# A vision tower's second attention: rows of tokens, with the head layout made in DRAM

## The edit

The projection takes tokens as rows: the turned tokens are the stationary operand and the weights stream through, 512 and 256 columns wide. Queries, keys and values then stand as rows of tokens; they are stored to DRAM as they are and loaded again in the layout of heads, in pieces of 16 numbers. The same is done, the other way, with the results. Scores are taken for pairs of heads: 32 rows of queries against keys that are repeated twice under a mask, in four row groups of the array, each with a bank of its own. The sum of the probabilities comes from the columns of ones beside the values, as in the first attention, and the division follows the value matmul. The loops over tiles are unrolled, with projection two tiles ahead of scores, and the final rows two behind. The weighted sum of gathered expert rows moves in part to ScalarE from the fourth tile on. The scatter and gather take 113 rows of a tile instead of 128. In the expert stage SyncE's order of loads is changed, and the down weights come in one transfer instead of three.

```diff
             def load_down(e, u):
-                sp.dma_start(dn_w[u][:, 0, :], dram["dn_w"][bass.ds(e, 1), 0:P, :].rearrange("o p n -> (o p) n")
+                sp.dma_start(dn_w[u][:], dram["dn_w"][bass.ds(e, 1), :, :, :].rearrange("o p k n -> (o p) k n")
                              ).then_inc(dn_loaded[u], 16)
-                for lo in (0, P - F0B):
-                    sp.dma_start(dn_w[u][lo:lo + F0B, 1, :],
-                                 dram["dn_w"][bass.ds(e, 1), P:F0, :].rearrange("o p n -> (o p) n")
-                                 ).then_inc(dn_loaded[u], 16)
...
                 next_rows(k + 4, k)
+                next_gate_up(k + 4, k)
                 next_down(k + 2, k)
-                next_gate_up(k + 4, k)
             with sp.Fori(0, E0 // 2 - 3) as i:
                 for u in range(2):
+                    next_rows(i * 2 + u + 6, u)
                     store_results(i * 2 + u, u)
-                    next_rows(i * 2 + u + 6, u)
+                    next_gate_up(i * 2 + u + 6, u)
                     next_down(i * 2 + u + 4, u)
-                    next_gate_up(i * 2 + u + 6, u)
             for k in range(E0 - 4, E0):
                 store_results(k - 2, k % 2)
...
+            def store_qkv(t):
+                sp.wait_ge(qkv_ready, t + 1)
+                sp.dma_start(qkv_flat[t].rearrange("n i (q f) -> (i q) n f", f=D),
+                             qkv_rows.rearrange("p (n f) -> p n f", n=3)).then_inc(qkv_stored, 16)
+            def head_rows(t, im, n):
+                flat = qkv_flat[t, n, im, :]
+                return bass.AP(flat.tensor, flat.offset, [[HD, SLOT], [S * HD, HEADS], [1, HD]])
+            def load_queries_and_keys(t):
+                sp.wait_ge(qkv_stored, 16 * (t + 1))
+                if t >= 2:
+                    sp.wait_ge(qk_turned, t - 1)
+                for im in range(2):
+                    for n in range(2):
+                        sp.dma_start(QK_rows[t % 2][SLOT * im:SLOT * im + SLOT, n, :].rearrange("q (h d) -> q h d", d=HD),
...
+            def load_values(t):
+                if t >= 2:
+                    sp.wait_ge(attended1, t - 1)
+                for im in range(2):
...
+                        sp.dma_start(VB[t % 2][SLOT * o:SLOT * o + SLOT, im, :, (HD + 1) * o:(HD + 1) * o + HD],
+                                     rows[:, :, o, :]).then_inc(v_loaded[t % 2], 16)
...
+            def move_results(t):
+                sp.wait_ge(cx1_ready, t + 1)
+                for im in range(2):
+                    sp.dma_start(ctx_flat[t, im, :].rearrange("(h q d) -> q h d", h=HEADS, d=HD),
+                                 CX[t % 2][SLOT * im:SLOT * im + S, :, :]).then_inc(cx1_stored, 16)
...
+            def load_results(t):
+                sp.wait_ge(cx1_stored, 32 * (t + 1))
+                if t >= 2:
+                    sp.wait_ge(cx1_turned, t - 1)
+                for im in range(2):
+                    sp.dma_start(CX_rows[t % 2][SLOT * im:SLOT * im + S, :],
...
+            for t in range(2):
+                store_qkv(t)
+                load_queries_and_keys(t)
+                load_values(t)
+            for t in range(TILES):
+                if t + 2 < TILES:
+                    store_qkv(t + 2)
+                    load_queries_and_keys(t + 2)
+                move_results(t)
+                if t + 2 < TILES:
+                    load_values(t + 2)
+                load_results(t)
...
+                        ins = nc.vector.scalar_tensor_tensor(stream, gathered_rows[t % 2][:, k, :], weights[:, t, k:k + 1],
+                                                             stream, ALU.mult, ALU.add)
+                        if k < TOP0 - 1:
+                            steps.do(ins)
+                else:
...
-            def add_qkv_bias(j, u):
-                ve.wait_ge(qk_ready, j * 2 + (u + TILES + 1))
-                src = psum[0:QKV_ROWS, 4 * u:4 * u + 4, 0:CG * PAIR].rearrange("p b (c x) -> p b c x", c=CG)
-                dst = positions[u][0:QKV_ROWS, 0:LONG].rearrange("p (x b c) -> p b c x", b=4, c=CG)
-                bias = repeat(bqkv1[:].rearrange("p (b c) -> p b c", b=4), PAIR)
-                nc.vector.tensor_tensor(dst, src, bias, ALU.add).then_inc(qkv_ready, 1)
-
-            def probabilities(j, u):
-                ve.wait_ge(exped1, j * 2 + u + 1)
-                pr = PR[u][:, :, 0:S]
-                steps.do(nc.vector.tensor_reduce(den[u][:], pr, AX.X, ALU.add))
-                steps.do(nc.vector.reciprocal(rden[u][:], den[u][:]))
-                nc.vector.tensor_tensor(pr, pr, repeat(rden[u][:], S), ALU.mult).then_inc(probs_ready, 1)
...
+            def add_qkv_bias(t):
+                ve.wait_ge(qkv_done, t + 1)
+                if t > 0:
+                    ve.wait_ge(qkv_stored, 16 * t)
+                src = psum[:, 0:2, :].rearrange("p b x -> p (b x)")[:, 0:3 * D]
+                nc.vector.tensor_tensor(qkv_rows, src, bqkv1[:], ALU.add).then_inc(qkv_ready, 1)
+            def key_pairs(t):
+                ve.wait_ge(qk_turned, t + 1)
+                keys = psum[:, 3, 0:KD * P].rearrange("p (m q) -> p m q", q=SLOT)[:, :, 0:S]
+                keys = keys.unsqueeze(2).to_broadcast([P, 4, 2, S])
+                mask = repeat(spread(cols("pair_mask"), 4), S)
+                nc.vector.tensor_tensor(KB1[t % 2], keys, mask, ALU.mult).then_inc(kb1_ready, 1)
+            def shift_scores(t):
+                ve.wait_ge(scored1, t + 1)
+                sc = psum[:, 4:8, 0:4 * S].rearrange("p r (m k) -> p r m k", k=S)
+                sm = SM[t % 2][:].rearrange("p (r m) k -> p r m k", r=4)
+                mx = top[t % 2][:].rearrange("p (r m) -> p r m", r=4)
+                steps.do(nc.vector.tensor_reduce(mx, sc, AX.X, ALU.max))
+                nc.vector.tensor_tensor(sm, sc, repeat(mx, S), ALU.subtract).then_inc(shifted1, 1)
+            def scale_heads(t):
+                ve.wait_ge(attended1, t + 1)
+                if t >= 2:
+                    ve.wait_ge(cx1_stored, 32 * (t - 1))
+                o = psum[:, 6, 0:HP * VW].rearrange("p (h x) -> p h x", x=HD + 1)
+                steps.do(nc.vector.reciprocal(rden[t % 2][:], o[:, :, HD:HD + 1].rearrange("p h x -> p (h x)")))
+                nc.vector.tensor_tensor(CX[t % 2][:], o[:, :, 0:HD], repeat(rden[t % 2][:], HD), ALU.mult
+                                        ).then_inc(cx1_ready, 1)
...
-            def values(j, u):
-                act.wait_ge(values_turned, j * 2 + u + 1)
-                v = bank(u, 0)[:, 0:D].rearrange("p (i h d) -> p i h d", i=2, h=HP)
-                for o in range(2):
-                    lo, hi = SLOT * o, SLOT * o + SLOT
-                    ins = nc.scalar.copy(VB[u][lo:hi, :, :, (HD + 1) * o:(HD + 1) * o + HD], v[lo:hi])
-                ins.then_inc(values_ready, 1)
...
+            def weigh_results(t):
+                act.wait_ge(gathered[t % 2], 16 * TOP0 * ((t + 1) // 2 if t % 2 else t // 2))
+                for k in range(TOP0):
+                    row_k = gathered_rows[t % 2][:, k, :]
+                    ins = nc.scalar.activation(row_k, row_k, ACT.Copy, scale=weights[:, t, k:k + 1])
+                ins.then_inc(weighted, 1)
...
-            def qkv_by_chunks(j, u, chunks):
-                pe.wait_ge(NT_ready, j * 2 + (u + TILES + 1))
-                tokens = [NT[u][:, f, :].rearrange("p (i q) -> p i q", i=2)[:, :, 0:S] for f in range(KD)]
-                for c in chunks:
-                    at = c % CG * PAIR
-                    mm = product(bank(u, c // CG)[0:QKV_ROWS, at:at + PAIR].rearrange("p (i q) -> p i q", i=2),
-                                 [(wqkv1[:, f, c, :], tokens[f]) for f in range(KD)])
-                return mm
...
-            def score_long(j, u):
-                pe.wait_ge(keys_ready, j * 2 + u + 1)
-                pe.sem_inc(passed, 1)
-                for im in range(2):
-                    for h in range(HEADS):
-                        at = (im * HEADS + h) * S
-                        mm = product(scores(u)[SLOT * im:SLOT * im + SLOT, h // HG, h % HG * S:(h % HG + 1) * S],
-                                     [(positions[u][0:HD, at:at + SLOT], KP1[u][0:HD, at:at + S])])
-                mm.then_inc(scored, 1)
...
+            def project_rows(t):
+                pe.wait_ge(rows_T_ready, t + 1)
+                product(psum[:, 0, 0:2 * D], [(NT[t % 2][:, f, :], wqkv1[:, f, 0:2 * D]) for f in range(KD)])
+                product(psum[:, 1, 0:D], [(NT[t % 2][:, f, :], wqkv1[:, f, 2 * D:3 * D]) for f in range(KD)]
+                        ).then_inc(qkv_done, 1)
...
+            def score_pairs(t):
+                pe.wait_ge(q_copied, t + 1)
+                pe.wait_ge(kb1_ready, t + 1)
+                if t > 0:
+                    pe.wait_ge(cx1_ready, t)
+                if t >= 3:
+                    pe.wait_ge(logits_copied, t - 2)
+                for g in range(KD):
                     for im in range(2):
```

(284 more changed lines are left out.)

294 lines of the change are left out of this document (114 added, 180 removed).

## The computation

```python
def _L1_attn_ref(x, wq, bq, wk, bk, wv, bv, wo, bo, gamma, beta):
    B, S, E = x.shape          # 16, 49, 256
    H, D = 16, 16
    Q = (x @ wq + bq).reshape(B * H, S, D)
    K = (x @ wk + bk).reshape(B * H, S, D)
    V = (x @ wv + bv).reshape(B * H, S, D)
    scores = jnp.einsum('bqd,bkd->bqk', Q, K) / jnp.sqrt(jnp.float32(D))
    ctx = jnp.einsum('bqk,bkd->bqd', softmax(scores), V).reshape(B, S, E)
    out = ctx @ wo + bo + x
    return layernorm(out) * gamma + beta
```

## Where the time went without the edit

| what | value |
|---|---|
| time, median of three runs | 716.65 us (714.85 to 717.52) |
| the profiled execution's own time | 720.3 us |
| its span | 718.5 us |
| TensorE (PE) busy | 538.1 us (75%), 4593 matmuls |
| VectorE (DVE) busy | 442.9 us (62%) |
| ScalarE (ACT) busy | 266.4 us (37%) |
| GpSimd (POOL) busy | 250.5 us (35%) |
| DMA packets, bytes | 40381, 75.48 MB |
| of these under 512 bytes | 7310 |
| bias addition of the second attention, by the chain: starts for five tiles in a row | 455.81, 484.58, 510.03, 538.79, 566.56 us |
| PE busy from 440 to 600 us | 142 us of 160 |
| mean granted TensorE clock of the execution | 0.811 |

### One profiled run, no edit

The page is one execution under the profiler, slowest core; times in us unless marked ns, Lnnn a source line. Parts: engine busy times, 40 slices in busy tenths (PEclk is TensorE's granted clock), DMA queues, the critical chain, the costliest instruction groups (busy, mean ns, idle before and its releaser), DMA issues.

```text
span 718.5 us, 12857 instructions
## 1 busy us (share of the span) xinstructions
PE 538.1 (75%) x4593; PEld 480.2 (67%) x4593; DVE 442.9 (62%) x1001; ACT 266.4 (37%) x487; POOL 250.5 (35%) x245
## 2 busy tenths in 40 slices
PE   4787777776148888888840698898898797668993
PEld 3665566554148877887740697797797796467993
DVE  3667788776317887788852446666764755353443
ACT  0123333323325665556530124344333434242220
POOL 0013444446543443334317840415415104013430
PEclk9978988875569999999975676767767877679998
DMA  9901143111146777767742210101101001004301
GB/s 314 408 28 52 60 168 132 41 40 51 62 139 192 223 241 240 229 215 238 234 148 76 62 41 1 41 7 45 34 11 45 0 0 45 1 3 163 108 17 45
DMA packets 40381, 75.48 MB, mean 105 GB/s; under 512 B 7310, under 2 KB 17310, under 8 KB 40094
## 3 DMA queue, kind: packets, MB, share of 16 engines
q1 hardware_dynamic: 34206, 62.22, 26.3%
q0 software_dynamic: 6144, 12.87, 5.6%
HBM read 52.99 MB, written 25.99 MB: 110 GB/s over the span
## 4 chain that ended last, share of the span: by engine, by line
PE 36%; DVE 29%; issue 12%; DMA 10%; ACT 5%; SPq 3%; POOL 3%; DVEq 0%; ACTq 0%; POOLq 0%
PE psum L1277 30%; DMA gu_w<-in_gu_w 7%; DVE H L812 4%; PE psum L1547 3%; DVE work L834 3%; PE psum L1288 2%; SPq L441 2%; DVE dn_low L775 2%; ACT QK L552 2%; DVE N_low L762 1%; POOL spare L1208 1%; ACT N_high L1038 1%; DVE top L565 1%; DVE room L566 1%; DVE stats L586 1%
## 5 line engine op out<-in xcount | busy, mean ns | idle before, releaser
L1178 POOL DMA_INDIRECT expert_rows<-row,slots x64 | 70.6, 1102 | 80.4 <-DVE slots L701 47.1
L1277 PE MATMUL psum<-N_high,w_high 128*128 128x256 f32 (+1 forms) x264 | 85.6, 324 | 16.1 <-POOL w_low L1193 14.0
L1193 POOL TENSOR_TENSOR w_low<-gu_w,w_high 128x768 fp32r<-128x768 f32 x32 | 58.7, 1836 | 100.8 <-ACT w_high L1034 100.8
L1277 PE MATMUL psum<-N_low,w_high 128*128 128x256 f32 (+1 forms) x264 | 82.6, 313 | 0.0
L1277 PE MATMUL psum<-N_high,w_low 128*128 128x256 f32 (+1 forms) x264 | 82.4, 312 | 0.0
L1208 POOL DMA_INDIRECT spare<-expert_results,slots x64 | 64.9, 1014 | 32.9 <-issue 18.2
L1277 PEld LDWEIGHTS psum<-N_high,w_high 128*128 128x128 f32 x264 | 53.6, 203 | 21.8 <-issue 18.6
L1277 PE MATMUL psum<-NT,wqkv 128*80 128x98 f32 x512 | 64.0, 301 | 0.5 <-ACT NT L990 0.5
L1277 PEld LDWEIGHTS psum<-NT,wqkv 128*80 128x80 f32 x512 | 62.0, 197 | 1.1 <-ACT NT L990 0.9
L1227 POOL TENSOR_TENSOR N_low<-CXT,N_high 128x98 fp32r<-128x98 f32 x16 | 6.1, 402 | 148.1 <-ACT logits L1119 148.1
L986 ACT ACTIVATE dev<-moments,const 128x1 f32<-128x1 f32 x40 | 11.8, 295 | 113.5 <-DVE moments L588 113.4
(11 more groups left out here) (192 smaller groups left out, 1307.4 us busy)
## 6 DMA issues: line engine op xcount, KB each, us to landing
gu_w<-in_gu_w SPq DMA_DIRECT2D x32, 384.0 KB, 3.8
expert_rows<-zeros SPq DMA_DIRECT2D x2, 4096.0 KB, 22.8
xrows<-expert_rows SPq DMA_DIRECT2D x32, 256.0 KB, 3.7
expert_results<-y_rows SPq DMA_DIRECT2D x32, 256.0 KB, 3.7
dn_w<-in_dn_w SPq DMA_DIRECT2D x32, 128.0 KB, 2.4
dn_w<-in_dn_w SPq DMA_DIRECT2D x64, 64.0 KB, 2.3
gu_w<-in_w SPq DMA_DIRECT2D x9, 384.0 KB, 3.0
room<-comb_flat SPq DMA_DIRECT2D x4, 784.0 KB, 4.3
```

The costliest lines, as they stand in the source:

```text
L1178: pool.indirect_dma_start(table, bass.IndirectOffsetOnAxis(ap=slots[:, t, k:k + 1], axis=0), row[t % 2][:], None, bounds_check=E0 * CAP - ...
L1193: nc.gpsimd.tensor_tensor(gu_low[u][:], gu_w[u][:].rearrange("p k n -> p (k n)"), gu_high[u][:].bitcast(F32), ALU.subtract).then_inc(gu_lo ...
L1277: mm = nc.tensor.matmul(dst, a, b, start=(n == 0), stop=(n == len(terms) - 1))
```

## On the chip

Change in run time: +18.9%.

The changed kernel takes 852.85 us (median of four, 849.8 to 853.6) where the kernel before takes 717.09: a ratio of 1.189, 95% interval 1.185 to 1.193. It is slower by 136 us.

A forecast was written before the change was run, and what follows sets the result against it. The prediction took TensorE as the second attention's bound, at about 27.7 us a tile. With 43 us less there and 12 us less in the expert stage it forecast 662 us, range 622 to 715.

The forecast's parts named there:

- 43 us less in the second attention: Second attention: a period near 20 us gives 8 x 7.7 = 62 us less, minus some 19 us, so 43 us.
- 12 us less in the expert stage: Expert stage: the new load order removes part of ScalarE's 39.8 us weight wait and TensorE's 14.6 us idle, counted as 12 us.
- the attention's detour: Second attention: queries, keys, values and results go through DRAM in 64-byte pieces, 7,712 a tile or 482 per DMA engine.
- near 20: Second attention: expected period in us from one tile to the next, where a tile took about 27.7 us.
- the 19 us taken off for a longer lead-in and drain: Second attention: some 19 us subtracted from the 62 us saved over eight tiles, leaving 43 us.
- TensorE at 10 us a tile: Second attention: estimate of TensorE's time with wide projection and 16 matmuls each for scores and values; over 20 us before.
- eight of 256: Second attention: profile rows read as eight 256-column matmuls in 3.57 us, pricing the new projection's 1,536 columns at about 2.7 us.
- 14 us a tile: Second attention: guessed DMA queue time for the 64-byte pieces, 482 per engine, at a third of the average packet's 88 ns.
- the 29 that were guessed: Second attention's detour: guessed ns for a 64-byte piece, put as a third of the 88 ns average hardware-queue packet.
- The case that the prediction made against itself: Second attention: 64-byte pieces cost 60 ns or more, queues need 29 us a tile, results stall TensorE; about 745 us.
- TensorE's 14.6 idle us in 100: Expert stage: TensorE's idle time waiting for split weights and rows, part of which the new load order should take away.

## Looking back

### Why the prediction was wrong

The prediction was 662 us, from two terms: 43 us less in the second attention and 12 us less in the expert stage. The kernel took 852.85 us.

- **The step that failed is a term that the sum lacks.** The prediction added up the attention's detour, TensorE's work and the order of loads, and put the line of the diff that takes 113 rows instead of 128 in scatter and gather at nothing, without a reason. That line is the main cause of the outcome: with that count back at 128, and everything else of the change kept, the kernel took 632.51 us, 220 us less, and the kernel before with 113 rows alone took 865.42 us, 148.5 us more than its 716.88. With 113 rows GpSimd spent 2.4 us on each of 128 indirect transfers instead of 1.0, each took 480 packets instead of 48, and a scatter landed in 7.9 us instead of 2.4, by the medians of the changed kernel and the kernel before. Why 113 rows do that is not shown.
- **Where it came onto the path.** In the scatter VectorE waited 54.0 us for earlier scatters to land and free its row buffers, and the experts' first rows were loaded at 299.0 us instead of 203.2. In the second attention the gather of a tile (19.1 us from the first start to the eighth, 8.59 until that has landed), its weighting (3.31) and its sum (3.70) make 34.7 of the 39.0 us from one gather to the next. GpSimd cannot run ahead, since in its program order the residual rows stand ahead of the next gather and wait for a sum that VectorE makes only after it has combined the tile gathered last; the profile shows that wait as 46.4 us of GpSimd behind VectorE's signal in 250 us.
- **"43 us less in the second attention": near, once the row count is taken out, and in part by luck.** With the order of loads alone the kernel took 675.99 us, and with the whole change at 128 rows 632.51, so the rest of the change, which was not taken apart, is worth 43.5 us; from the first gather to the router's sigmoid the traces show 208.1 us instead of 258.1. A tile took 19.1 us in the mean of seven steps where "near 20" was said, and 26.6 before. The way there was other than argued: the first steps took 14.4 us and the last 23.7, because the same loop of gather, weighting and sum, which the prediction did not look at, binds even at 128 rows. And the 19 us taken off for a longer lead-in and drain were 2.7: what is left of the stage beside the seven steps is 74.4 us with 128 rows, 71.7 before.
- **"TensorE at 10 us a tile" came out, with one term misread.** With 128 rows TensorE was busy 72.9 us of the 135 from 355 to 490 us, 10.3 us for each step of 19.1. But the prediction priced the new projection at 2.7 us, from "eight of 256" columns in 3.57 us. Those are eight records of four matmuls; read so, 1,536 columns come to 5.4 us, and the projection took 5.17 in the changed kernel.
- **"14 us a tile" for the pieces of 64 bytes was twice too much.** With 128 rows the hardware queue's packets took 37.6% of 16 engines over 630.1 us, and with the new order alone 26.6% over 681.3: 891 us more, summed over the engines, for 66,976 more packets, some 61,700 of them the pieces of 64 bytes: 13 ns each against the 29 that were guessed. That is 7 us a tile for each engine. The trace's own packets of 64 bytes took 11.4 ns in the mean. The case that the prediction made against itself, that these pieces cost 60 ns, keep the queues busy for 29 us a tile and bring the kernel to 745 us, did not come about: its direction was right by luck, for a cause that was not at work.
- **"12 us less in the expert stage" was too small.** The new order of loads, with the single transfer of the down weights, gave 41 us by itself; the two were not taken apart. The prediction took a part of TensorE's 14.6 idle us in 100. With the two, ScalarE's wait for the gate and up weights falls from 39.8 us in 100 to 3.2 in 70, and nearly all of TensorE's idle time goes: it is busy 69.59 us of 70. Besides, and this the prediction had no term for, a matmul takes 117 ns of TensorE's busy time instead of 132. The granted clock rose from 0.95 to 1.00, which explains a part of that; the rest stays open.

### What to carry to other kernels

A transfer of fewer rows is not a cheaper one: price every line of a diff that changes the shape of a transfer, even one that only leaves padding out, and look at packets per transfer (480 against 48 here, for the same rows in use) before looking at bytes. Keep the row count of an indirect transfer at 128, or at one that measures like it, and let out-of-range indices skip the padding, as both kernels here do. When a change carries several edits, run its parts alone: here one constant hid gains of 41 us (the loads) and 43.5 us (the rest) under a loss of 220.

### What the runs showed of the hardware that was not expected

Fewer rows cost more, and not in the order of their number: a gather took GpSimd 1.01 us with 128 rows, 1.09 with 120, 1.34 with 116, 1.22 with 114 and 2.44 with 113. With 113 rows hardly more than one packet with rows was under way at once (1.6 in the mean), with 128 rows 7.9. And a packet of 64 bytes through the hardware queue is cheap, about 13 ns of an engine's time (an estimate, worked out above from two kernels' queues): even with a detour of 7,712 pieces a tile the second attention was 50 us shorter than before, once the rows were 128 again. A load of 64 KB in such pieces landed in 3.1 us there, by the median, and in 5.1 us in the changed kernel with 113 rows; the line is that of 128 rows:

```profile
work<-qkv_flat SPq DMA_DIRECT2D x32, 64.0 KB, 3.1
```
